# Layer 0 of an attention chain: the query mask and the value bias laid into PSUM by one bf16 matmul per tile, the bias split into three bf16 parts

## The chip, the cores and the metric

One Trainium2 chip, one program on all 8 cores, each core with its own sixteen of the 128 batch rows and no exchange between cores. The metric is the device time in microseconds of the slowest core, the median of the runs. TensorE is called PE here, its weight loads PEld, VectorE DVE, ScalarE ACT, GpSimd POOL and SyncE SP. The suffix q marks an engine's sequencer when it issues a DMA.

## The reference, cut to what matters

```python
# layer 0: queries x, keys and values from ctx (128 x 64 x 128, f32), 16 heads of 8
q = relu(x @ Wq + bq);  k = relu(ctx @ Wk + bk);  v = relu(ctx @ Wv + bv)
scores = where(mask[b, query], (q . k) / sqrt(8), 1e-9)   # the mask is by query row
x = layernorm(softmax(scores) . v + x, gamma, beta)
# layer 1: self attention of x with an output projection, residual, layernorm
# layer 2: cross attention to ctx, residual, layernorm; then a feed-forward of 512, residual, layernorm
```

A masked query row scores nearly the same on all keys. The kernel gets this by adding -1e38 to all features of that query ahead of the relu, so that the query becomes zero. The value bias bv is added ahead of the relu too.

## The kernel before

A core has 1024 rows, 8 tiles of 128 rows (two batch rows of 64 each). Each tile runs through three attention layers, so there are G = 24 tile steps `Tile(n)`: n = 0 to 7 is layer 0, 8 to 15 layer 1, 16 to 23 layer 2. The feed-forward part follows, beside the last steps. There is one hand-written instruction order per engine; the engines meet at semaphores only.

On PE, iteration i of the main loop does in this order: for tile i + 2 the key projection (L449), the query projection (L457) and the value projection (L472), in layer 0 with the mask (L462) and the bias (L476) added by a second matmul each; `turn_back` (L537/L557) of tile i - 2; `turn_scores` (L502), the four transposes of the first half of tile i's shifted scores; `score` (L490) of tile i + 1; `weigh_values` (L523) of tile i - 1; and the second half of `turn_scores`. Iterations 2 and 3 also hold `project_b_v` (L617), iteration 5 and later ones `turn_inputs` (L421) and, up to iteration 10, `project_ahead` (L431).

On DVE each tile has one reduction of the row maxima (L902), two subtractions (L910, first and second half), and then small work of older tiles: the reciprocal (L931), residual (L956), normalisation (L942), the moments (L966, L970). `score` of tile i + 1 waits for both subtractions of tile i, since it writes the same PSUM banks; the maxima of tile i + 1 wait for that score. POOL spreads the keys over the heads (L1117) and does parts of the layer norm. ACT takes keys and queries out of PSUM (L736, L749), the exponentials (L776), and the values.

The mask: DVE turns the integer mask into 0 or -1e38 in `lay_masks` (8 rows of bf16, the rest zeros), and a matmul whose stationary operand is a column of the identity (`tile_of`, bf16) lays row t on all 128 features of tile t. The bias: b_v0 is loaded by DMA into row 0 of the zeroed `lay_bias` (f32), and an f32 matmul with the identity's first column lays it on all rows of a tile. In the trace an f32 matmul of this kernel shows as two weight loads and two matmuls, a bf16 one as one of each.

The head: POOL sets the constants, PE warms up on `one` (L622, 28 matmuls, then 3 and 5 more between the first projections), ACT and SP issue the loads. Keys of tile 0 are taken and spread by DVE (L996, L1004), and the first score waits for that. Tiles 0 to 2 use banks of their own.

Of the kernel before, what the change touches and what calls it, by code (L numbers as in the profile page):

```python
# [38 lines left out]
B_V_AT = (2, 3)  # L39

# [34 lines left out]
def build(nc, a, out):  # L75
    ctx = ExitStack()
    with ctx:
# [6 lines left out]
        def sem(name):  # L84
            return ctx.enter_context(nc.semaphore(name))
# [20 lines left out]
        lay_masks = sb("lay_masks", [P, P], BF16)  # L106
        tile_of = sb("tile_of", [P, TILES], BF16)
        b_v_out = sb("b_v_out", [P, ATTN - 1, D])
        lay_bias = sb("lay_bias", [P, P])
# [74 lines left out]
        rows_ready = sem("rows_ready")  # L184
        tile_of_set = sem("tile_of_set")
        first_keys = sem("first_keys")
# [74 lines left out]
        def v_at(g):  # L261
            if g.n in (1, 2):
                return (ot_bank if g.n == 1 else tail_bank)[:, 2 * P:3 * P]
            return proj_bank[:, 2 * P:3 * P]

# [148 lines left out]
        def _(pe):  # L414
# [37 lines left out]

            def project_queries(g):

                if g.n == 0:
                    pe.wait_ge(first_q_loaded, 16)
                last = nc.tensor.matmul(q_at(g), w_of(g, 1), q_in(g), start=True, stop=g.layer > 0)  # L457
                if g.layer == 0:
                    if g.n == 0:
                        pe.wait_ge(mask_laid, 1)  # L460
                        pe.wait_ge(tile_of_set, 1)
                    last = nc.tensor.matmul(q_at(g), tile_of[:, g.tile:g.tile + 1].to_broadcast([P, P]), lay_masks[:, :],  # L462
                                            start=False, stop=True)
                if g.n < 3:
                    last.then_inc(first_queries, 1)

            def project_values(g):
                if g.n == 0:
                    pe.wait_ge(w_v0_loaded, 16)
                elif g.n < 3:  # L470
                    pe.wait_ge(q_ready, g.n + 1)
                last = nc.tensor.matmul(v_at(g), kv_in(g), w_of(g, 2), start=True, stop=g.layer > 0)  # L472
                if g.layer == 0:
                    if g.n == 0:
                        pe.wait_ge(b_v_loaded, 16)
                    last = nc.tensor.matmul(v_at(g), ident[:, 0:1].to_broadcast([P, P]), lay_bias[:, :],  # L476
                                            start=False, stop=True)
                last.then_inc(projected, 1)
# [236 lines left out]
        def _(act):  # L715
# [116 lines left out]
            act.wait_ge(lay_zeroed, 1)  # L832
            act.dma_start(lay_bias[0:1, :], a["b_v0"].rearrange("(a n) -> a n", a=1)).then_inc(b_v_loaded, 16)
# [64 lines left out]
        def _(dve):  # L898
# [107 lines left out]
            def lay_mask():  # L1006
                dve.wait_ge(mask_loaded, 16)
                dve.wait_ge(lay_zeroed, 2)
                nc.vector.tensor_scalar(lay_masks[0:TILES, :], mask_i[:, :], 0.0, MASKED, ALU.is_equal, ALU.mult)\
                    .then_inc(mask_laid, 1)  # L1010
# [93 lines left out]
        def _(pool):  # L1104
# [46 lines left out]

            def add_b_v(n):
                pool.wait_ge(b_v_copied, n + 1)
                pool.wait_ge(shifts_added, 1)
                row = wide[:, R_OUT + n, :]
                nc.gpsimd.tensor_tensor(row, row, b_v_out[:, n, :], ALU.add).then_inc(rows_ready, 1)
# [11 lines left out]
            nc.gpsimd.memset(lay_bias[:, :], 0.0).then_inc(lay_zeroed, 1)  # L1168
            nc.gpsimd.memset(lay_masks[:, :], 0.0).then_inc(lay_zeroed, 1)
# [9 lines left out]
            nc.gpsimd.tensor_copy(tile_of[:, :], ident[:, 0:TILES]).then_inc(tile_of_set, 1)  # L1179
# [65 lines left out]
```

## Time and profile before

| | |
|---|---|
| time, median of 3 runs | 115.42 us (115.12 to 115.72) |
| time of the profiled execution | 116.44 us |
| its span on the slowest core | 114.6 us (core 4) |
| spans of the other seven cores | 112.3 to 113.0 us |
| busy share PE, PEld, DVE | 95%, 79%, 86% |
| busy share ACT, POOL | 71%, 71% |

What lies around the span of the profiled execution is 116.44 - 114.6 = 1.84 us. The page gives the busy time of each engine, slices of the span, the chain of work that ended last, and the costliest groups. A row of the timeline has the start in us, the time in us that the row covers, the engine, the line of the kernel, the operation with the tile written and the tiles read, and the number of merged instructions. Square brackets hold the idle time of the engine just ahead of it and who ended that. Matmuls overlap, so the start of the next row tells better than a row's own length how long PE was held.

### The profile page before, as it was taken

What the parts mean: (1) busy time and instruction counts of PE and PEld (TensorE: products, weight loads), DVE (VectorE), ACT (ScalarE), POOL (GpSimd) and SP (SyncE); (2) the same over time, 40 slices, a digit from 0 to 9 for tenths busy, and PEclk for the clock granted to TensorE, in tenths of its full rate; (3) what the DMA queues carried; (4) which work ended last, traced back from release to release, by engine and by line L of the source; (5) the groups of instructions that cost most, each with busy time, mean ns of one, the idle gap of its engine ahead of it and who ended that gap; (6) DMA issues with size and microseconds to landing.
All of it is one profiled execution on the core that took longest, in us unless ns stands there. A gap on an engine that the chain in (4) does not pass through costs nothing.

```text
span 114.6 us, 4992 instructions; the slowest of 8 cores (112.3 to 114.6 us)
## 1 busy us (share of the span) xinstructions
PE 108.6 (95%) x1800; PEld 90.9 (79%) x1800; DVE 98.7 (86%) x251; ACT 81.3 (71%) x242; POOL 80.8 (71%) x193
## 2 busy tenths in 40 slices
PE   6999999999999999999999999999999999999930
PEld 6869777888778987779877888777788789999930
DVE  5345698999899999999999999999999984979991
ACT  2317866777789888798787977777975867778700
POOL 5004444477889888889888898888988425898851
PEclk9999999999999999999999999999999999999996
DMA  2788312213214132010111111111111000000021
GB/s 62 171 203 265 122 28 81 78 32 92 47 28 111 32 78 64 20 26 19 28 24 24 25 29 19 25 26 18 26 25 32 19 0 6 0 26 23 23 69 46
DMA packets 10697, 5.94 MB, mean 52 GB/s; under 512 B 7081, under 2 KB 10034, under 8 KB 10674
## 3 DMA queue, kind: packets, MB, share of 16 engines
q1 hardware_dynamic: 10384, 5.43, 19.0%
q8 instruction: 14, 0.23, 0.9%
q10 hardware_dynamic: 290, 0.21, 0.6%
q14 instruction: 9, 0.07, 0.3%
HBM read 3.55 MB, written 0.52 MB: 36 GB/s over the span
## 4 chain that ended last, share of the span: by engine, by line
PE 80%; DVE 8%; POOL 4%; DMA 3%; issue 3%; POOLq 1%; DVEq 0%
PE pt_bank L502 20%; PE score_banks L490 14%; PE ot_bank L523 12%; PE proj_bank L472 5%; PE proj_bank L457 4%; PE tail_bank L537 4%; PE ot_bank L548 3%; DMA with_w_k<-first_k 3%; PE proj_bank L449 3%; PE tail_bank L557 3%; DVE f_scaled L982 2%; DVE f_stats L966 2%; PE proj_bank L591 2%; PE proj_bank L421 2%; PE proj_bank L476 1%
## 5 line engine op out<-in xcount | busy, mean ns | idle before, releaser
L902 DVE TENSOR_REDUCE row_max<-score_banks 128x16 f32<-128x1024 f32 x24 | 29.4, 1224 | 4.9 <-PE score_banks L490 4.4
L910 DVE TENSOR_TENSOR shifted<-score_banks,row_max 128x512 f32<-128x512 f32 x48 | 30.9, 686 | 0.8
L1117 POOL TENSOR_TENSOR Kx<-KT,own_head 128x256 f32<-128x256 f32 x34 | 20.7, 613 | 14.7 <-ACT KT L736 14.7
L776 ACT ACTIVATE PT<-pt_bank 128x512 f32<-128x512 f32 x48 | 29.2, 608 | 1.2 <-PE pt_bank L502 1.1
L502 PE MATMUL pt_bank<-ident,shifted 128*128 128x128 f32 x192 | 29.6, 277 | 0.0
L502 PEld LDWEIGHTS pt_bank<-ident,shifted 128*128 128x128 f32 x192 | 21.6, 141 | 1.3 <-DVE shifted L910 0.2
L787 ACT ACTIVATE OT<-ot_bank 128x256 f32<-128x256 f32 x24 | 9.2, 383 | 13.8 <-PE ot_bank L523 13.5
L523 PEld LDWEIGHTS ot_bank<-PT,Vx 128*18 128x18 f32 x768 | 12.0, 114 | 8.8 <-DMA Vx<-Vn 6.9
L490 PE MATMUL score_banks<-Kx,QT 32*64 32x256 f32 x384 | 17.0, 409 | 0.2
L523 PE MATMUL ot_bank<-PT,Vx 128*18 128x64 f32 x768 | 15.8, 223 | 0.0
L1127 POOL TENSOR_TENSOR a_rstd<-a_var_eps,neg_half 128x1 f32<-128x1 f32 x24 | 13.6, 567 | 2.0
L1149 POOL TENSOR_TENSOR x_bias<-a_scaled,wide_rows 128x128 f32<-128x128 f32 x24 | 10.9, 454 | 1.9
L1124 POOL TENSOR_SCALAR a_var_eps<-a_mean_var 128x1 f32<-128x1 f32 x24 | 5.3, 222 | 8.3 <-DVE a_mean_var L970 7.8
L1144 POOL TENSOR_TENSOR a_scaled<-state,wide_rows 128x128 f32<-128x128 f32 x24 | 10.9, 456 | 0.0
L490 PEld LDWEIGHTS score_banks<-Kx,QT 32*64 32x64 f32 x384 | 6.1, 132 | 4.7 <-ACT QT L749 3.5
L801 ACT ACTIVATE state<-a_z,a_shift,a_rstd 128x128 f32<-128x128 f32 x18 | 8.9, 496 | 0.0
L537 PE MATMUL tail_bank<-ident,OT 114*128 114x114 f32 x48 | 8.6, 261 | 0.0
L609 PE MATMUL score_banks<-w,hidT 128*128 128x128 f32 x64 | 8.3, 275 | 0.0
L931 DVE RECIPROCAL inv_sum<-tail_bank 128x16 f32<-128x16 f32 x24 | 6.1, 252 | 2.4 <-PE tail_bank L557 2.4
L749 ACT ACTIVATE QT<-proj_bank,with_w_k 128x128 f32<-128x128 f32 x21 | 7.8, 371 | 0.0
L609 PEld LDWEIGHTS score_banks<-w,hidT 128*128 128x128 f32 x64 | 7.7, 192 | 0.0
L720 ACT ACTIVATE xcT<-proj_bank,with_w_k 128x128 f32<-128x128 f32 x16 | 7.6, 473 | 0.0
(131 smaller groups left out, 225.7 us busy)
## 6 DMA issues: line engine op xcount, KB each, us to landing
Vx<-Vn SPq DMA_DIRECT2D x84, 18.0 KB, 1.8
wide_rows<-wide SPq DMA_DIRECT2D x1, 704.0 KB, 11.2
xcT<-turned SPq DMA_DIRECT2D x1, 512.0 KB, 9.8
state<-x SPq DMA_DIRECT2D x2, 256.0 KB, 6.5
w<-weights SPq DMA_DIRECT2D x2, 256.0 KB, 2.9
out<-state SPq DMA_DIRECT2D x8, 64.0 KB, 1.5
w_kqv<-weights SPq DMA_DIRECT2D x2, 192.0 KB, 2.7
xcT<-turned SPq DMA_DIRECT2D x1, 256.0 KB, 7.5
```

The lines of the kernel that those rows point to most:

```text
L490: last = nc.tensor.matmul(score_banks[b * S:(b + 1) * S, r, 0:OWN * S], QT[strip, g.slot, b * S:(b + 1) * S], Kx[strip, g.par, b, :, :], s ...
L502: last = nc.tensor.transpose(pt_bank[:, c * P:(c + 1) * P], shifted[:, g.par, h, 2 * c:2 * c + 2, :], ident[:, :])
L523: last = nc.tensor.matmul(ot_bank[32 * c:32 * c + 2 * VC, h * P + b * S:h * P + (b + 1) * S], Vx[:, g.slot, b, :, :, h * HP + c], PT[:, g. ...
L537: last = nc.tensor.transpose(tail_bank[:, h * P:h * P + USED], OT[0:USED, g.par, h, :], ident[0:USED, 0:USED])
L609: last = nc.tensor.matmul(f_y(f), hidT[:, f % 2, c, :], w_2[:, c, :], start=(c == 0), stop=(c == FCH - 1))
L776: nc.scalar.activation(PT[:, g.par, h, :, :].rearrange("p c q -> p (c q)"), pt_bank[:, :], ACT.Exp, scale=SCALE).then_inc(pt_ready[h], 1)
L902: nc.vector.tensor_reduce(row_max[:, g.par, :, :].rearrange("p g (r h) -> p (g r) h", h=OWN), every, AX.X, ALU.max).then_inc(max_ready, 1)
L910: nc.vector.tensor_tensor(shifted[:, g.par, h, :, :].rearrange("p (r h) k -> p r h k", h=OWN), scores(h), top.to_broadcast([P, 2, OWN, S]) ...
L1117: last = nc.gpsimd.tensor_tensor(Kx[:, g.par, b, :, :], keys, own, ALU.mult)
L1127: nc.gpsimd.tensor_tensor(t.rstd[:, slot:slot + 1], t.var_eps[:, slot:slot + 1], neg_half[:, :], ALU.pow)\
L1144: nc.gpsimd.tensor_tensor(an.scaled[:, g.par, :], state[:, g.tile, :], wide[:, R_G + g.layer, :], ALU.mult)\
L1149: nc.gpsimd.tensor_tensor(x_bias[:, g.tile, :], an.scaled[:, g.par, :], wide[:, R_OUT + g.layer, :], ALU.add)\
```

## The change

The bias gets 72 rows in SBUF by a broadcast DMA (`b_v0`), and POOL splits it into high + middle + low parts of bf16, whose sum is the f32 bias. A single tile `lay` (bf16, 128 x 256) replaces `lay_masks` and `lay_bias`: its columns 0 to 127 hold the masks in rows 0 to 7, its columns 128 to 255 hold the three parts, each repeated on 8 rows, from row 0, 32 and 64. `tile_of` now has three ones per column, in rows t, 32 + t and 64 + t, so that one column picks mask row t and all three parts. Tiles 3 to 7 get mask and bias from one bf16 matmul of 256 columns ahead of the query projection (`lay_in`), and query and value projection accumulate onto it. Tiles 0 to 2 keep a mask matmul, and their bias matmul becomes bf16.

```diff
+        def laid_at_once(g):
+            return 3 <= g.n < TILES
...
+            def lay_in(g):
+                nc.tensor.matmul(proj_bank[:, P:3 * P], tile_of[:, g.tile:g.tile + 1].to_broadcast([P, P]), lay[:, :],
+                                 start=True, stop=False)
...
             def project_queries(g):
                 if g.n == 0:
                     pe.wait_ge(first_q_loaded, 16)
-                last = nc.tensor.matmul(q_at(g), w_of(g, 1), q_in(g), start=True, stop=g.layer > 0)
-                if g.layer == 0:
+                if laid_at_once(g):
+                    lay_in(g)
+                last = nc.tensor.matmul(q_at(g), w_of(g, 1), q_in(g), start=not laid_at_once(g), stop=g.layer > 0)
+                if g.layer == 0 and not laid_at_once(g):
...
             def project_values(g):
-                last = nc.tensor.matmul(v_at(g), kv_in(g), w_of(g, 2), start=True, stop=g.layer > 0)
-                if g.layer == 0:
+                last = nc.tensor.matmul(v_at(g), kv_in(g), w_of(g, 2), start=not laid_at_once(g), stop=g.n >= 3)
+                if g.n < 3:
                     if g.n == 0:
-                        pe.wait_ge(b_v_loaded, 16)
-                    last = nc.tensor.matmul(v_at(g), ident[:, 0:1].to_broadcast([P, P]), lay_bias[:, :],
+                        pe.wait_ge(parts_laid, 3)
+                    last = nc.tensor.matmul(v_at(g), tile_of[:, g.tile:g.tile + 1].to_broadcast([P, P]), lay_parts,
                                             start=False, stop=True)
...
-            act.wait_ge(lay_zeroed, 1)
-            act.dma_start(lay_bias[0:1, :], a["b_v0"].rearrange("(a n) -> a n", a=1)).then_inc(b_v_loaded, 16)
+            act.dma_start(b_v0[:, :], a["b_v0"].rearrange("(a n) -> a n", a=1).to_broadcast([PART_ROWS, D]))\
+                .then_inc(b_v_loaded, 16)
...
+            def lay_bias_parts():
+                pool.wait_ge(b_v_loaded, 16)
+                pool.wait_ge(lay_zeroed, 1)
+                nc.gpsimd.tensor_copy(high[:, :], b_v0[:, :]).then_inc(high_made, 1)
+                pool.wait_ge(high_made, 1)
+                nc.gpsimd.tensor_tensor(rest[:, :], b_v0[:, :], high[:, :], ALU.subtract).then_inc(rest_made, 1)
+                rows = slice(HIGH_AT, HIGH_AT + TILES)
+                nc.gpsimd.tensor_copy(lay[rows, P:2 * P], high[rows, :]).then_inc(parts_laid, 1)
+                pool.wait_ge(rest_made, 1)
+                nc.gpsimd.tensor_copy(middle[:, :], rest[:, :]).then_inc(middle_made, 1)
+                pool.wait_ge(middle_made, 1)
+                rows = slice(LOW_AT, LOW_AT + TILES)
+                nc.gpsimd.tensor_tensor(lay[rows, P:2 * P], rest[rows, :], middle[rows, :], ALU.subtract)\
+                    .then_inc(parts_laid, 1)
+                rows = slice(MIDDLE_AT, MIDDLE_AT + TILES)
+                nc.gpsimd.tensor_copy(lay[rows, P:2 * P], middle[rows, :]).then_inc(parts_laid, 1)
...
-            nc.gpsimd.memset(lay_bias[:, :], 0.0).then_inc(lay_zeroed, 1)
-            nc.gpsimd.memset(lay_masks[:, :], 0.0).then_inc(lay_zeroed, 1)
+            nc.gpsimd.memset(lay[:, :], 0.0).then_inc(lay_zeroed, 1)
...
-            nc.gpsimd.tensor_copy(tile_of[:, :], ident[:, 0:TILES]).then_inc(tile_of_set, 1)
+            nc.gpsimd.tensor_tensor(two_of[:, :], ident[:, HIGH_AT:HIGH_AT + TILES], ident[:, MIDDLE_AT:MIDDLE_AT + TILES],
+                                    ALU.add).then_inc(two_of_set, 1)
+            pool.wait_ge(two_of_set, 1)
+            nc.gpsimd.tensor_tensor(tile_of[:, :], two_of[:, :], ident[:, LOW_AT:LOW_AT + TILES], ALU.add)\
+                .then_inc(tile_of_set, 1)
+            lay_bias_parts()
+            pool.wait_ge(parts_laid, 3)
             pool.wait_ge(own_set, 1)
             spread_keys(Tile(1))
```

## Rows read from the trace of the kernel before

**Rows 1.** The head line of the page: the span and its range over the cores

```profile
span 114.6 us, 4992 instructions; the slowest of 8 cores (112.3 to 114.6 us)
```

**Rows 2.** Page, the chain that ended last, by engine

```profile
PE 80%; DVE 8%; POOL 4%; DMA 3%; issue 3%; POOLq 1%; DVEq 0%
```

**Rows 3.** Timeline of core 4, DVE: the row maxima of tiles 3 to 7

```profile
19.52 1.22 DVE L902 TENSOR_REDUCE row_max<-score_banks 128x16 f32<-128x1024 f32 x1 [0.47 <-PE score_banks L490]
...
23.18 1.23 DVE L902 TENSOR_REDUCE row_max<-score_banks 128x16 f32<-128x1024 f32 x1
...
26.66 1.22 DVE L902 TENSOR_REDUCE row_max<-score_banks 128x16 f32<-128x1024 f32 x1
...
30.45 1.22 DVE L902 TENSOR_REDUCE row_max<-score_banks 128x16 f32<-128x1024 f32 x1 [0.32 <-PE score_banks L490]
...
33.93 1.22 DVE L902 TENSOR_REDUCE row_max<-score_banks 128x16 f32<-128x1024 f32 x1
```

**Rows 4.** Timeline of core 4, DVE: the subtractions of tiles 3 and 5

```profile
20.78 1.29 DVE L910 TENSOR_TENSOR shifted<-score_banks,row_max 128x512 f32<-128x512 f32 x2
...
27.92 1.29 DVE L910 TENSOR_TENSOR shifted<-score_banks,row_max 128x512 f32<-128x512 f32 x2
```

**Rows 5.** Timeline of core 4, PE, tile 4 in iteration 2

```profile
17.44 0.22 PE L462 MATMUL proj_bank<-lay_masks,tile_of 128*128 128x128 bf16 x1
17.50 0.44 PE L472 MATMUL proj_bank<-w_v,xcT 128*128 128x128 f32 x2
17.77 0.39 PE L476 MATMUL proj_bank<-lay_bias,ident 128*128 128x128 f32 x2
18.00 0.36 PE L537 MATMUL tail_bank<-ident,OT 114*128 114x114 f32 x2
```

**Rows 6.** Timeline of core 4, PE: the scores of tiles 4 and 6

```profile
22.38 0.69 PE L490 MATMUL score_banks<-Kx,QT 32*64 32x256 f32 x16
...
29.65 0.69 PE L490 MATMUL score_banks<-Kx,QT 32*64 32x256 f32 x16
```

**Rows 7.** Timeline of core 4, the head, PE and DVE

```profile
5.48 0.69 DVE L1004 TENSOR_TENSOR Kx<-KT,own_head 128x512 f32<-128x512 f32 x1
...
6.54 1.16 PE L490 MATMUL score_banks<-Kx,QT 32*64 32x256 f32 x16
...
9.28 0.63 PE L476 MATMUL proj_bank<-lay_bias,ident 128*128 128x128 f32 x2
...
9.71 0.69 PE L449 MATMUL tail_bank<-xcT,with_w_k 128*128 128x128 f32 x2
...
11.04 0.60 PE L502 MATMUL pt_bank<-ident,shifted 128*128 128x128 f32 x4
```

**Rows 8.** Timeline of core 6, PE, the head of a core that is early

```profile
5.80 0.69 PE L490 MATMUL score_banks<-Kx,QT 32*64 32x256 f32 x16 [0.47 <-DVE Kx L1004]
...
7.31 0.39 PE L476 MATMUL proj_bank<-lay_bias,ident 128*128 128x128 f32 x2
```

**Rows 9.** Timeline of core 4: DVE beside POOL, in the tail

```profile
98.89 0.60 DVE L982 SCALAR_TENSOR_TENSOR f_scaled<-f_z,f_mean_var,wide_rows 128x128 f32<-128x128 f32 x1
```

**Rows 10.** The same stretch, POOL

```profile
98.88 0.46 POOL L1149 TENSOR_TENSOR x_bias<-a_scaled,wide_rows 128x128 f32<-128x128 f32 x1
```

**Rows 11.** All instructions of L982: shortest, median and longest, ns

```profile
L982 DVE SCALAR_TENSOR_TENSOR f_scaled<-f_z,f_mean_var,wide_rows x8: 340/348/611, 98.9 to 111.4; 128x128 f32<-128x128 f32 x8
```

**Rows 12.** Timeline of core 4, POOL in the head: constants, then the spreading

```profile
2.08 0.19 POOL L1179 CAST tile_of<-ident 128x8 bf16<-128x8 f32 x1
...
9.51 1.18 POOL L1117 TENSOR_TENSOR Kx<-KT,own_head 128x256 f32<-128x256 f32 x2 [7.25 <-ACT KT L736]
```

**Rows 13.** DMA issues of core 4: KB each, us from issue to landing

```profile
xcT<-turned SPq DMA_DIRECT2D x1, 128.0 KB, 3.9
...
w_v<-weights ACTq DMA_DIRECT2D x1, 64.0 KB, 3.2
```

**Rows 14.** Page: DMA rate of core 4 in 40 slices of 2.9 us

```profile
GB/s 62 171 203 265 122 28 81 78 32 92 47 28 111 32 78 64 20 26 19 28 24 24 25 29 19 25 26 18 26 25 32 19 0 6 0 26 23 23 69 46
```

More of the change, by code:

```diff
@@ L39 @@
 B_V_AT = (2, 3)
+HIGH_AT, MIDDLE_AT, LOW_AT = 0, 32, 64
+PART_ROWS = LOW_AT + TILES
 C_KQ, C_B1 = 0, 2 * ATTN
@@ L103, in build @@
         mask_i = sb("mask_i", [TILES, P], I32)
-        lay_masks = sb("lay_masks", [P, P], BF16)
+        lay = sb("lay", [P, 2 * P], BF16)
+        lay_mask, lay_parts = lay[:, 0:P], lay[:, P:2 * P]
         tile_of = sb("tile_of", [P, TILES], BF16)
+        two_of = sb("two_of", [P, TILES])
         b_v_out = sb("b_v_out", [P, ATTN - 1, D])
-        lay_bias = sb("lay_bias", [P, P])
+        b_v0 = sb("b_v0_rows", [PART_ROWS, D])
+        high = sb("high", [PART_ROWS, D], BF16)
+        rest = sb("rest", [PART_ROWS, D])
+        middle = sb("middle", [PART_ROWS, D], BF16)
         state = sb("state", [P, TILES, D])
@@ L184, in build @@
         rows_ready = sem("rows_ready")
+        two_of_set = sem("two_of_set")
         tile_of_set = sem("tile_of_set")
+        high_made = sem("high_made")
+        rest_made = sem("rest_made")
+        middle_made = sem("middle_made")
+        parts_laid = sem("parts_laid")
         first_keys = sem("first_keys")
@@ L461, in project_queries @@
                         pe.wait_ge(tile_of_set, 1)
-                    last = nc.tensor.matmul(q_at(g), tile_of[:, g.tile:g.tile + 1].to_broadcast([P, P]), lay_masks[:, :],
+                    last = nc.tensor.matmul(q_at(g), tile_of[:, g.tile:g.tile + 1].to_broadcast([P, P]), lay_mask,
                                             start=False, stop=True)
@@ L1007, in lay_mask @@
                 dve.wait_ge(mask_loaded, 16)
-                dve.wait_ge(lay_zeroed, 2)
-                nc.vector.tensor_scalar(lay_masks[0:TILES, :], mask_i[:, :], 0.0, MASKED, ALU.is_equal, ALU.mult)\
+                dve.wait_ge(lay_zeroed, 1)
+                nc.vector.tensor_scalar(lay[0:TILES, 0:P], mask_i[:, :], 0.0, MASKED, ALU.is_equal, ALU.mult)\
                     .then_inc(mask_laid, 1)
```

## The prediction

> **What bounds the kernel now.** I read the page first: the chain that ended last is PE for 80% of the span [rows 2], which suggests that every PE instruction taken out shortens the time. The timeline says that this is true in some iterations only. The beat of the kernel is the distance between two row maxima on DVE. From tile 3 on these start at 19.52, 23.18, 26.66 and 30.45 [rows 3], so the beats are 3.66, 3.48 and 3.79 us, and the next, to 33.93 [rows 3], is 3.48 again. The 3.48 is a floor that DVE and the score set together, without any PE projection in it: maxima 1.22, two subtractions 1.29, then the next score can begin about 0.15 after the second subtraction, holds PE for 0.69, and the next maxima follow 0.1 behind; with 0.04 between maxima and subtraction that is 3.49. (The 0.15 and the 0.1 are the gaps that I see where nothing else is in the way, the latter between the end of a score and the next maxima.) So PE's savings count only in beats above 3.48, and only down to it.
>
> Two such beats lie in layer 0. In the first, the subtractions of tile 3 end at 20.78 + 1.29 = 22.07 [rows 4] and the score of tile 4 starts at 22.38 [rows 6], 0.31 later instead of 0.15: PE was late with the four transposes ahead of it. In the second, the subtractions end at 27.92 + 1.29 = 29.21 [rows 4] and the score starts at 29.65 [rows 6], 0.44 later; iteration 5 holds `turn_inputs` and `project_ahead` beside layer 0's extra matmuls.
>
> The head is a matter of its own. On core 4 the first score ends at 6.54 + 1.16 = 7.70 [rows 7]; with 0.1, the maxima's 1.22, 0.04 and half of the 1.29, the first half of tile 0 is subtracted at about 9.71, but its transposes start at 11.04 [rows 7]: PE is the bound up to there. The f32 bias matmul is 9.71 - 9.28 = 0.43 long there [rows 7], against 18.00 - 17.77 = 0.23 later [rows 5]; that is TensorE at its 1.2 GHz level first and at 2.4 GHz afterwards (the page's clock line prints full speed throughout, so I go by the durations). The other cores rise earlier: on core 6 the first score takes 0.69, not 1.16 [rows 7, 8]. Spans are 112.3 to 114.6 [rows 1]; the late riser is the slowest core, and it is the metric.
>
> **What the change takes off PE.** Between 17.44 and 18.00 PE passes mask, value and bias, one, two and two weight loads: 0.56 for five, 0.11 a load [rows 5]. The matmuls with 128 columns follow their loads. Tiles 3 to 7: mask and bias, three loads, give way to one load with a matmul of 256 bf16 columns. An f32 matmul of 128 columns is two passes of 0.11 each [rows 5], and bf16 128 columns pass in 17.50 - 17.44 = 0.06 [rows 5], so 256 take about 0.11, which is just what the next load needs. Saved: two loads, 0.22 a tile, 1.1 us over five tiles. The unseen thing is the 256-column form; it costs from 0.11 (value taken: twice the row it is nearest to) to 0.22 (should the next load wait for it), so the saving lies between 0.11 and 0.22. Tiles 0 to 2: the bias's two loads become one, 0.11 each, or 0.21 at the slow clock (half of 0.43).
>
> **What of it is on the path.** Head, core 4: tile 0's bias lies in the slow stretch (0.21) and tile 1's in the fast one (0.11), both ahead of the transposes at 11.04 for which DVE's data had long been ready: 0.32. Next late there is nothing: even 0.32 sooner, 10.72, is behind 9.71. On an early core these 0.32 are worth 0, since its transposes wait for DVE already. Tile 2 and tile 3: their beat is at the floor, bound by DVE; 0. The beat of 3.66: it can fall to the floor of about 3.49, and the saving of 0.22 suffices: 0.17. The beat of 3.48: 0. The beat of 3.79: 0.44 minus 0.15 is 0.29 of room, the saving 0.22 fits wholly. Together 0.32 + 0.17 + 0.22 = 0.71 us. From there on layer 1 runs at the floor, DVE and PE in lockstep, and nothing waits for a transfer of fixed date, so I take the gain to reach the end unchanged. The lower bound, with 0.11 a tile instead of 0.22, is 0.32 + 0.11 + 0.11 = 0.54.
>
> **What it adds.** (1) On POOL: one more small operation ahead of `tile_of` (0.19 to 0.25, as [rows 12]) and one memset less. `tile_of` moves from 2.27 to about 2.5, wanted by PE only after 5 us. Hidden. (2) The bias parts. They start when the 72-row load lands. It is issued right behind the load of w_v (issue at 1.22), which lands 3.2 later [rows 13], at 4.4; the first turned tile, issued at 1.65, lands 3.9 later [rows 13], at 5.55. I bound the landing by these two and take 4.8, nearer to w_v since it is the same queue with only 36 KB more. Then four copies and two subtractions: a copy costs between 0.19 (128x8) [rows 12] and 0.46 (a 128x128 operation with two inputs) [rows 10], I take 0.29, the subtractions 0.46, and some 0.08 for each of four dependent steps: 4 x 0.29 + 2 x 0.46 + 0.3 = 2.4. All at the low price 6 x 0.19 + 0.3 = 1.4, all at the high one 6 x 0.46 + 0.3 = 3.1. Parts ready at 4.8 + 2.4 = 7.2, bounds 5.8 and 8.65. (3) The new wait: PE at the bias of tile 0, with everything of PE queued behind it (keys of tile 2, the transposes, score of tile 1). Core 4 gets there at 9.28 [rows 7], core 6 at 7.31 [rows 8]. So it is covered on core 4 by 0.6 even at the far bound, and covered by hardly anything on an early core; but that core has over 1 us in hand against the slowest. (4) POOL's own queue: `spread_keys` of tile 1 stands behind the parts. POOL idles 7.25 us until 9.51 there [rows 12]; 7.2 fits on core 4. (5) 36 KB in a stretch where the loads overlap; at the 171 to 265 GB/s of the head [rows 14], about 0.2 us on the turned tiles, which on core 4 are there already. 0, at worst 0.2.
>
> (6) Contention. The parts run from about 4.8 to 7.2, and that is when DVE spreads tile 0's keys, 5.48 to 6.17 [rows 7], an operation with both inputs in SBUF. The tail shows what this does: the scaling of L982, with two SBUF inputs as well, takes 0.60 when POOL's addition of L1149 runs at the same moment [rows 9, 10], with a median of 0.348 over its eight [rows 11]: 0.26 for one POOL operation of 0.46. Over 0.69 + the delay itself one to two POOL operations fit, so the spreading grows by 0.26 to 0.52; I take 0.4. It has cover: it ended at 6.17 and the score began at 6.54 after the warm-up matmuls, so about 0.27 is free with 0.1 for the signal. Cost on core 4: 0.13, say 0.15, bounds 0 and 0.25. On core 6 the score waited for this very operation (0.47 idle) [rows 8], so there it costs the full 0.4. The Trainium skill, "GPSIMD Engine Reference", section "Key points", says that GpSimd shares its SBUF interfaces with VectorE and contends with DVE instructions that have two SBUF inputs. The trace agrees, by 0.26 us for one pair; by that rule the head pays and the steady state does not, as the big subtractions there read one input from PSUM.
>
> **Sum.** 0.71 - 0.15 = 0.56 us. The profiled execution of 116.44 would become 115.88. The median of 115.42 lies 1.02 lower, so its slowest core spans about 113.6, between the early cores and core 4; I assume that it too is held by PE in the head, and put the forecast at 115.42 - 0.56 = 114.86.
>
> **Rivals.** (a) The head gives nothing, since in the timed runs the slowest core rises early enough for DVE to bound it: then 0.17 + 0.22 = 0.39 less up to 0.4 of contention, gain 0 to 0.39, around 115.2. For it: seven of eight cores are such cores. Against: the slowest is the one that counts. (b) All goes well: no contention, because the load lands after the spreading; 0.71, 114.7, and up to 0.03 more for each beat near the floor. (c) Slower: the wait for the parts. With a landing at 5.55 and 3.1 of POOL work the parts are ready at 8.65. On a core that reaches the bias at 7.31, the wait is 1.34; some 0.4 of it is absorbed (0.15 gap ahead of the transposes, the bias load saved, the first score's slack) and 0.39 is paid by the later beats: 0.55 net, but it becomes the metric only if that core is also the slowest, or if the slowest core arrives near 8. It decides from parts ready later than about 8.1. Price there: 115.42 + 0.55 = 115.97. (d) The change does not do what it says: the 256-column matmul holds the next load, or the floor is really 3.6 and more is lost to DVE; then 0.1 to 0.2 remains and contention takes it, 115.4.
>
> **How the numbers follow.** Forecast case 0.50 (114.65 to 115.05), (a) 0.18, (b) 0.14, (c) 0.10, (d) 0.08. About 0.5%, or 0.58 us, is what a measurement of this kernel can tell from no change; the forecast's 0.56 sits right at it. Half of its case (0.25) and (b) with most of its 0.14, and a little of (a), are faster: 0.40. The other half, nearly all of (a), and (d) are within: 0.48. Slower 0.12: (c), and some for a run whose clocks rise later. The range takes in (b) with its bounds, 114.3, and (c) up to its middle, 115.7.
>
> **What would show it.** Right: the 3.66 beat becomes about 3.49, the 3.79 beat about 3.57, all later ones stay 3.48; bias rows show one load; the 256-column matmul is followed by the query's 0.11 later. The first spreading on DVE shows over 0.69 where POOL's parts overlap it. Wrong: an idle of PE ahead of tile 0's bias matmul, released by POOL; later beats that rise above 3.48; a core whose clock rises at another time than before, which moves the time by as much as the whole change and would hide it.

## The result, and the profile after

The change makes the kernel slower: 120.07 us (median of 8 runs, from 119.5 up) against 115.28 us for the kernel before beside it (114.89 to 116.35), a ratio of 1.0397 with the interval [1.0354, 1.044]. The forecast was 114.86, and even its slower rival stopped at 115.97. The ratio compares fast runs alone, which leaves out, among others, one run of the changed kernel of 132.8 us. In every run of the changed kernel 2 to 6 cores, other ones each time, have a mean granted clock below 0.98, while only 4 of the 71 runs of the kernel before that stand beside the experiments have such a core. The profiled execution of the changed kernel took 119.86 us, and the low clock turns out to be part of what the change does.

The head of the page of the changed kernel, with busy times, slices, queues and the chain:

```profile
span 118.1 us, 4973 instructions; the slowest of 8 cores (112.8 to 118.1 us)
PE 107.4 (91%) x1787; PEld 89.2 (75%) x1787; DVE 98.6 (83%) x251; ACT 81.3 (69%) x242; POOL 83.0 (70%) x199
...
PE   6824899999999999999999999999999999999940
...
PEclk9998559999999999999999999999999999999997
...
GB/s 78 81 170 253 209 30 0 91 85 31 77 58 30 107 28 104 30 20 31 22 30 20 27 27 19 31 19 24 25 27 27 25 0 6 0 25 22 22 72 44
...
PE 74%; DVE 7%; DMA 7%; POOL 5%; issue 3%; ACTq 1%; POOLq 1%; DVEq 0%
```

DMA has 7% of the chain where it had 3% [rows 2], and POOL 5% where it had 4%. PE's third slice (5.9 to 8.9 us) is busy for only two tenths, and the granted clock falls to a half in the fifth and sixth. In its second slice core 5 moved 81 GB/s, where core 4 before moved 171 [rows 14]. The span that was 112.3 to 114.6 over the cores [rows 1] is 112.8 to 118.1.

The list of waits of core 5, the slowest (total us, times, longest), and the DMA issues of the same core (KB, us to landing):

```profile
POOL high L1178 <- DMA b_v_rows<-b_v: 7.6, 1, 7.6
PEld ot_bank L465 <- DMA xcT<-turned: 4.0, 1, 4.0
```

```profile
xcT<-turned SPq DMA_DIRECT2D x1, 256.0 KB, 9.0
...
xcT<-turned SPq DMA_DIRECT2D x1, 128.0 KB, 8.5
...
w_v<-weights ACTq DMA_DIRECT2D x1, 64.0 KB, 4.3
```

The 128 KB are the first turned tile. It takes 8.5 us to land instead of 3.9, and w_v takes 4.3 instead of 3.2 [rows 13]. Over all cores the first turned tile landed in 3.2 to 4.5 us before and lands in 4.2 to 8.5 now. The timeline of core 5 shows where the time goes:

```profile
10.11 0.29 POOL L1178 CAST high<-b_v_rows 72x128 bf16<-72x128 f32 x1 [7.56 <-DMA b_v_rows<-b_v]
...
10.28 0.49 PE L465 MATMUL ot_bank<-xcT,with_w_k 128*128 128x128 f32 x2 [3.59 <-DMA xcT<-turned]
...
12.26 0.29 PE L499 MATMUL proj_bank<-lay,tile_of 128*128 128x128 bf16 x1 [0.77 <-POOL lay L1190]
...
15.04 1.16 PE L513 MATMUL score_banks<-Kx,QT 32*64 32x256 f32 x16
...
19.22 0.69 PE L513 MATMUL score_banks<-Kx,QT 32*64 32x256 f32 x16
```

PE waits twice, 3.59 us ahead of the keys of tile 1 and 0.77 for the bias parts. Tile 0's bias matmul, at 9.28 on core 4 before [rows 7], stands at 12.26. Core 0 of the same execution got its turned tile in time and shows the other wait alone. Its POOL and PE rows:

```profile
7.33 0.29 POOL L1178 CAST high<-b_v_rows 72x128 bf16<-72x128 f32 x1 [4.79 <-DMA b_v_rows<-b_v]
7.70 0.42 POOL L1180 TENSOR_TENSOR rest<-b_v_rows,high 72x128 f32<-72x128 f32 x1
8.07 0.28 POOL L1182 COPY lay<-high 8x128 bf16<-8x128 bf16 x1
...
9.15 0.28 POOL L1190 COPY lay<-middle 8x128 bf16<-8x128 bf16 x1
...
9.48 0.23 PE L499 MATMUL proj_bank<-lay,tile_of 128*128 128x128 bf16 x1 [1.49 <-POOL lay L1190]
...
10.97 0.69 PE L513 MATMUL score_banks<-Kx,QT 32*64 32x256 f32 x16
...
14.46 0.69 PE L513 MATMUL score_banks<-Kx,QT 32*64 32x256 f32 x16
```

The first copy starts between 6.59 (core 1) and 10.11 us (core 5), the bias matmul between 8.74 and 12.26, and PE idles ahead of it on all eight cores: 1.49, 0.94, 1.01, 1.10, 3.16, 0.77, 1.14 and 1.66 us.

The third part is the clock. Four stretches of core 5 (columns: stretch, us, busy time and count of PE, PEld, DVE, ACT and POOL, then granted clock, DMA share, GB/s):

```profile
0.00:5.90 5.90, 4.45 (x41) 3.98 (x41) 2.92 (x9) 1.85 (x3) 1.76 (x14) 1.00 0.48 79
5.90:14.00 8.10, 3.64 (x32) 2.79 (x33) 2.52 (x3) 1.98 (x7) 3.06 (x8) 0.82 0.75 212
14.00:30.00 16.00, 15.97 (x255) 12.22 (x253) 12.87 (x27) 11.00 (x32) 7.77 (x14) 0.88 0.20 54
30.00:50.00 20.00, 20.00 (x399) 16.38 (x384) 19.44 (x46) 17.07 (x51) 17.57 (x42) 1.00 0.25 64
```

The clock was at 2.4 GHz and fell to 1.2 at about 11 us, after the longer wait (the granted clock is 1.00 from 10 to 11 us, 0.51 from 11 to 12 and 0.50 from 12 to 17). It came back at about 17.7, in the third stretch. Between 6 and 20 us cores 2, 4 and 5 have a granted clock of 0.76 and the five others 1.00. Before, all eight had 1.00, but this column does not show core 4's slow first 11 us, which only the durations tell [rows 5, 7].

Core 5 ends 118.1 - 113.5 = 4.6 us behind core 0. The late bias matmul makes 12.26 - 9.48 = 2.78 of it. From there to the next score core 5 needs 2.78 and core 0 1.49, and to the score after that 4.18 against 3.49: 1.98 us more, with the matmuls at the longer duration until the clock is back. (The two come to 4.76, so 0.16 is made up again later.) Cores 2 and 7 part the two effects. Their bias matmuls start at nearly the same time, but only core 2 lost its clock. Core 2, then core 7:

```profile
10.86 0.29 PE L499 MATMUL proj_bank<-lay,tile_of 128*128 128x128 bf16 x1 [1.01 <-POOL lay L1190]
...
13.64 1.16 PE L513 MATMUL score_banks<-Kx,QT 32*64 32x256 f32 x16
```

```profile
10.71 0.23 PE L499 MATMUL proj_bank<-lay,tile_of 128*128 128x128 bf16 x1 [1.66 <-POOL lay L1190]
...
12.21 0.69 PE L513 MATMUL score_banks<-Kx,QT 32*64 32x256 f32 x16
```

Core 7 ends at 114.8 us and core 2 at 116.7, so losing the clock costs a core some 1.8 us here. Core 4, with the bias matmul at 10.99 and the low clock, ends at 116.8.

What the change takes off PE is there too. First the new matmul, all five of it on core 5 (shortest, median, longest in ns), then the row maxima of tiles 3 to 7 on core 0:

```profile
L471 PEld LDWEIGHTS proj_bank<-lay,tile_of x5: 99/100/100, 17.9 to 31.6; 128*128 128x128 bf16 x5
L471 PE MATMUL proj_bank<-lay,tile_of x5: 272/273/273, 18.0 to 31.7; 128*128 128x256 bf16 x5
```

```profile
18.87 1.23 DVE L925 TENSOR_REDUCE row_max<-score_banks 128x16 f32<-128x1024 f32 x1 [0.43 <-PE score_banks L513]
22.35 1.23 DVE L925 TENSOR_REDUCE row_max<-score_banks 128x16 f32<-128x1024 f32 x1
25.83 1.23 DVE L925 TENSOR_REDUCE row_max<-score_banks 128x16 f32<-128x1024 f32 x1
29.40 1.23 DVE L925 TENSOR_REDUCE row_max<-score_banks 128x16 f32<-128x1024 f32 x1
32.88 1.23 DVE L925 TENSOR_REDUCE row_max<-score_banks 128x16 f32<-128x1024 f32 x1
```

The beats are 3.48, 3.48, 3.57 and 3.48, where they were 3.66, 3.48, 3.79 and 3.48 [rows 3]. From tile 3 to tile 7 it is 14.01 instead of 14.41 us, a gain of 0.40.

### The profile page after: what moved, and what is told of

Its sections match the earlier page's. It is cut to its first block, busy times and chain, and to the rows that moved or that the text cites. A ratio compares the mean times of both kernels' runs of the same rounds, so it can differ in the third digit from the quotient of the medians.

```text
span 118.1 us, 4973 instructions; the slowest of 8 cores (112.8 to 118.1 us)
## 1 busy us (share of the span) xinstructions
PE 107.4 (91%) x1787; PEld 89.2 (75%) x1787; DVE 98.6 (83%) x251; ACT 81.3 (69%) x242; POOL 83.0 (70%) x199
## 3 DMA queue, kind: packets, MB, share of 16 engines
HBM read 3.59 MB, written 0.52 MB: 35 GB/s over the span
## 4 chain that ended last, share of the span: by engine, by line
PE 74%; DVE 7%; DMA 7%; POOL 5%; issue 3%; ACTq 1%; POOLq 1%; DVEq 0%
PE pt_bank L525 20%; PE score_banks L513 13%; PE ot_bank L546 11%; DMA b_v_rows<-b_v 7%; PE proj_bank L495 4%; PE proj_bank L480 4%; PE tail_bank L560 4%; PE ot_bank L571 3%; PE proj_bank L465 3%; PE tail_bank L580 3%; DVE f_scaled L1005 2%; DVE f_stats L989 2%; PE proj_bank L614 2%; PE proj_bank L437 1%; DVE f_z L984 1%
## 5 line engine op out<-in xcount | busy, mean ns | idle before, releaser
L525 PE MATMUL pt_bank<-ident,shifted 128*128 128x128 f32 x192 | 30.6, 283 | 0.0
L525 PEld LDWEIGHTS pt_bank<-ident,shifted 128*128 128x128 f32 x192 | 22.1, 145 | 1.5 <-DVE shifted L933 0.2
```

The costliest lines, as they stand in the source:

```text
L525: last = nc.tensor.transpose(pt_bank[:, c * P:(c + 1) * P], shifted[:, g.par, h, 2 * c:2 * c + 2, :], ident[:, :])
```

## The experiments

Three theories went in. A: it is the load itself. Its 72 descriptors all read the same 512 bytes of DRAM, and while they do, the core's other loads come slowly. B: it is many small descriptors beside the large ones, wherever they read. C: it is the wait for the parts, that is, POOL's chain. All ratios below are against the kernel before on the same chip.

**Own rows.** The changed kernel with 72 rows in DRAM, one for each descriptor: as many bytes and descriptors, the same wait.

```diff
-            act.dma_start(b_v0[:, :], a["b_v0"].rearrange("(a n) -> a n", a=1).to_broadcast([PART_ROWS, D]))\
-                .then_inc(b_v_loaded, 16)
+            act.dma_start(b_v0[:, :], a["b_v0"]).then_inc(b_v_loaded, 16)
...
-              "mask": np.ascontiguousarray(mask[c]), "weights": weights, "b_v0": v[L0 + "bv"], "wide": wide}
+              "mask": np.ascontiguousarray(mask[c]), "weights": weights, "b_v0": np.tile(v[L0 + "bv"], (PART_ROWS, 1)), "wide": wide}
```

> The changed kernel, but the 72 rows of the bias lie 72 times in device memory, so each of the 72 descriptors reads a row of its own; number, size, queue and place of the load are as in the change. Theory A (one 512-byte row read by 72 descriptors slows all loads of the core): the first copy on POOL (L1178) starts at 4.6 to 5.5 us instead of 6.6 to 10.1, the first turned tile is there before 6.6 on all cores, no PE idle over 0.5 us ahead of the bias matmul of tile 0, time 114.4 to 115.4. Theory B (72 more small packets take turns with the large packets of the other queue, whatever they read): the copy starts at 6.5 us or later on all cores and the time is 118 to 120.5, as the change. Theory C (the wait on POOL's chain of six operations alone): time falls by under 1 us against the change, as the chain stays 2.1 us.

Measured: 115.70 us, 0.9978 [0.9934, 1.0022]. The whole loss is gone, and A stands. No run has a core with a mean clock below 0.98, and the spans of the profiled execution are 112.4 to 113.0. The finer numbers expected for A were too good: the cast on POOL starts between 5.46 and 6.84, and the time lies above 115.4. On core 0, POOL and PE:

```profile
6.69 0.29 POOL L1177 CAST high<-b_v_rows 72x128 bf16<-72x128 f32 x1 [4.14 <-DMA b_v_rows<-b_v]
...
8.84 0.23 PE L499 MATMUL proj_bank<-lay,tile_of 128*128 128x128 bf16 x1 [1.29 <-POOL lay L1189]
```

So PE still waits for the parts, 0.20 to 1.29 us over the cores (over 0.5 on five, where none was expected), and still the kernel is no slower than before. C as the main cause is out. The second score now starts at 9.86 to 10.49 us, where before it started at 9.28 to 10.01 on seven cores and at 11.57 on core 4. So the wait may well take back what the beats give, but no run parts the two.

**The load alone.** The kernel before, with the 72-row load of one row behind its own bias load. Nobody uses the rows, and only SP waits for them, at the end.

```diff
+            act.dma_start(b_v0[:, :], a["b_v0"].rearrange("(a n) -> a n", a=1).to_broadcast([72, D]))\
+                .then_inc(b_v_rows_loaded, 16)
```

> The kernel before, with the change's broadcast load of 72 rows added behind its own bias load on ACT's queue; nothing waits for it but the end. Theory A: the turned tiles land late on several cores (PE idle of 1 to 3 us ahead of the keys of tile 1), and the time rises to 116.5 to 119. Theory B: turned tiles late by at most 0.3 us, time within 0.5 us of before. Theory C: no change, 115.3. The difference to the change is what the wait of the bias matmul costs by itself.

Measured: 119.31 us, 1.0347 [1.0278, 1.0416], nearly the whole loss with none of the arithmetic, and a little more than expected. PE waits for the second turned load (tile 2), not for tile 1 as expected, on six cores: 1.85, 1.95, 1.01, 3.24, 3.07 and 2.33 us on cores 1, 2, 3, 4, 6 and 7. Core 4 and its stretch from 6 to 20 us:

```profile
11.11 0.79 PE L452 MATMUL tail_bank<-xcT,with_w_k 128*128 128x128 f32 x2 [3.24 <-DMA xcT<-turned]
```

```profile
6.00:20.00 14.00, 10.67 (x132) 8.40 (x133) 7.27 (x11) 6.52 (x20) 3.55 (x6) 0.88 0.48 137
```

The clock falls back here too, in a kernel whose only new thing is a load, but less: in three of the five runs no core or one is below 0.98.

**Packed.** The changed kernel, with the bias as 128 more columns of the w_v load: no further descriptors, twice the bytes in each.

```diff
-            act.dma_start(w_v0[:, :], a["weights"][:, 0:D]).then_inc(w_v0_loaded, 16)
-            act.dma_start(b_v0[:, :], a["b_v0"].rearrange("(a n) -> a n", a=1).to_broadcast([PART_ROWS, D]))\
-                .then_inc(b_v_loaded, 16)
+            act.dma_start(w_v0_b[:, :], a["w_v0_b"]).then_inc(w_v0_loaded, 16)
```

> The changed kernel, but the bias comes as 128 further columns of the value weights' load (128 descriptors of 1024 bytes instead of 128 of 512 and 72 of 512); POOL waits for that load. No further descriptors and no row read twice. Theories A and B both: the copy on POOL starts at 4.3 to 5.2 us, parts ready at 6.5 to 7.3, before PE asks for them; time 114.3 to 115.2, the gain of 0.4 to 0.7 us that the two long beats and the head allow. Theory C: PE idle of 0.5 us or more ahead of the bias matmul stays on the early cores. Contention between POOL's parts and DVE's first spreading (L1027) should show here if anywhere: 0.95 to 1.1 us instead of 0.69.

Measured: 115.82 us, 1.0011 [0.9971, 1.0051]. The copy starts at 3.96 to 5.15, the parts are never waited for, and yet it is no faster, against the 114.3 to 115.2 expected. What the rows show is that the parts now run where the prediction had put them, beside the first spreading. On core 0:

```profile
5.67 1.02 DVE L1025 TENSOR_TENSOR Kx<-KT,own_head 128x512 f32<-128x512 f32 x1
...
8.93 0.49 PE L465 MATMUL tail_bank<-xcT,with_w_k 128*128 128x128 f32 x2 [0.38 <-DMA xcT<-turned]
```

The spreading takes 1.02, 0.88, 0.89, 0.69, 0.79, 0.79, 0.69 and 0.97 us on cores 0 to 7, against 0.69 [rows 7]. That is the contention of the prediction's step (6), at 0.10 to 0.33 on six cores. POOL's own operations beside it grow too, from 0.42 to 0.75 for a subtraction on core 0. The heavier first loads may cost something as well: PE waits up to 1.08 for a turned tile (core 2) and up to 0.75 for the first keys (core 5), against 0.43 and 0.20 before. How the lost gain divides between these was not measured.

**The load first.** The changed kernel with the broadcast ahead of the first keys and w_v on ACT's queue.

```diff
+            act.dma_start(b_v0[:, :], a["b_v0"].rearrange("(a n) -> a n", a=1).to_broadcast([PART_ROWS, D]))\
+                .then_inc(b_v_loaded, 16)
             act.dma_start(first_k[:, :], a["first_k"]).then_inc(first_k_loaded, 16)
             act.dma_start(w_v0[:, :], a["weights"][:, 0:D]).then_inc(w_v0_loaded, 16)
-            act.dma_start(b_v0[:, :], a["b_v0"].rearrange("(a n) -> a n", a=1).to_broadcast([PART_ROWS, D]))\
-                .then_inc(b_v_loaded, 16)
```

> The changed kernel, with the broadcast load of the bias issued first on ACT's queue, ahead of the first keys' load. That load is then issued 0.65 us later. Theory B (turns with large packets): the bias lands by about 4.5 us, as no large packet is under way yet, parts ready by 6.7, no wait at the bias matmul; time 115.3 to 116. Theory A (the same row read 72 times is slow by itself and holds the others): the bias lands after 5 us or the first keys land after 6 us, and the time is 117 or more.

Measured: 120.05 us, 1.0384 [1.0322, 1.0446]. The loss is the same size but falls on other loads. Core 2, POOL and PE:

```profile
7.41 0.29 POOL L1178 CAST high<-b_v_rows 72x128 bf16<-72x128 f32 x1 [4.86 <-DMA b_v_rows<-b_v]
...
9.15 0.80 PE L465 MATMUL score_banks<-with_w_k 128*128 128x128 f32 x2 [5.04 <-DMA with_w_k<-first_k]
```

The broadcast lands by 3.5 to 4.0 us on five cores and by 7.3 to 7.4 on three, and on those three the first keys come at about 9.2 to 9.5 (PE idle for 5.04 to 5.33). Being first in the queue doesn't make this load quick on every core, and it makes what stands beside and behind it late. All eight cores idle ahead of the first keys (0.59 us at least), and on all eight the first score takes 1.16 us, as before it did on core 4 alone [rows 7]: part of this loss too is a clock that comes up late.

**How many readers.** The kernel before with a load that nobody uses, as above: from one shared row to 24 partitions (and to 48, by that number alone), and from 72 rows of their own.

```diff
+            act.dma_start(b_v0[:, :], a["b_v0"].rearrange("(a n) -> a n", a=1).to_broadcast([24, D]))\
+                .then_inc(b_v_rows_loaded, 16)
...
+            act.dma_start(b_v0[:, :], a["b_v0_own"]).then_inc(b_v_rows_loaded, 16)
```

> The kernel before with the same 512-byte row loaded to 24 partitions instead of the 72 of the earlier run, nothing waits for it. If the harm grows with the number of readers of the row (theory A), the turned tiles of tile 2 are late by about a third of what 72 cause (idle of 0.3 to 1 us on the worst core) and the time is 115.5 to 117; if any broadcast of that row blocks the engines the same, it is 119.

> The kernel before with the shared row loaded to 48 partitions, nothing waits. With 24 readers the time was 1.0031 of before, with 72 it was 1.0347. If the harm is proportional to the readers above some 20, this lies between, 1.012 to 1.022; if it sets in by a step, it is either under 1.006 or over 1.028.

> The kernel before with a load of 72 separate rows of 512 bytes added in the same place, nothing waits for it. Theory A (it is the shared row): time within 0.5 us of before, 115.2 to 116.0, no core with more than 0.6 us of PE idle on a turned tile. Theory B (it is 72 small packets): 117 to 119.5, as with the shared row.

| readers | us | ratio | longest idle of PE ahead of a turned tile, profiled execution |
|---|---|---|---|
| 72, own rows | 115.86 | 1.0010 [0.9976, 1.0045] | 1.20 |
| 24, one row | 116.25 | 1.0031 [0.9993, 1.0069] | 1.11 |
| 48, one row | 117.05 | 1.0102 [1.0046, 1.0158] | 2.68 |
| 72, one row | 119.31 | 1.0347 [1.0278, 1.0416] | 3.24 |

The first and the last row hold as many descriptors and as many bytes (374 packets on ACT's queue in both), and differ only in where they read: B falls. The price grows faster than the number of readers, but two things besides that number are in it. A late load costs nothing until it is later than PE. And the spread differs: ACT's queue holds 290 packets before, and 374, 354 and 326 with 72, 48 and 24 rows, which is 12, 16 and 12 more than the rows. If there is one such packet for each DMA engine that takes part, an engine has six, three and two of the rows. I had expected 48 to cost 1.2% or more, so its 1.0% is a small miss; 24 can't be told from nothing. The own rows were to show a wait of at most 0.6 us and showed 1.20 on one core. That costs no measurable time here, and the expectation was too tight: 1.32 is seen on one core even without a load in this place (the second run of "Parts made late").

**Filler.** The changed kernel with 20 small bf16 matmuls, `fill(20)`, ahead of the keys of tile 1 and 20 ahead of tile 0's bias, in a PSUM bank that is free then. They keep PE busy in its waits and leave the waits where they are.

```diff
+            def fill(n):
+                for _ in range(n):
+                    nc.tensor.matmul(pt_bank[:, 0:P], one[:, :].to_broadcast([P, P]),
+                                     one[:, :].to_broadcast([P, P]), start=True, stop=True)
```

> The changed kernel with 20 warm-up matmuls (128 columns, bf16) in an unused bank ahead of the keys of tile 1 and 20 more ahead of the bias matmul of tile 0, where PE idles. On the cores on which PE waits anyway they cost nothing. If the fall of the TensorE clock to 1.2 GHz behind those waits is part of the loss (about 2.0 us on the slowest core: 1.3 between the bias matmul and the next score, 0.7 in the next beat), the time falls by 0.5 to 2 us, to 118 to 119.5, and fewer cores show a granted clock under 0.97. If the clock is only a by-product, the time stays at 119.8 to 121.

Measured: 118.44 us, 1.0226 [1.0136, 1.0315], from four runs of 117.65 to 119.98. In the profiled execution (117.66) all cores keep a clock of 0.992 or more and the spans are 114.0 to 115.9; in the two longer runs the lowest is 0.982 and 0.979. Core 0, one of the two slowest there: the turned tile is still late, but the next score is 3.49 us behind the first one shown, where core 5 of the changed kernel took 4.18. On all eight cores this takes 3.48 or 3.49, and from the bias matmul to the first of the two scores 1.47 to 1.50, where cores 2, 4 and 5 of the changed kernel took 2.78:

```profile
9.85 0.49 PE L465 MATMUL ot_bank<-xcT,with_w_k 128*128 128x128 f32 x2 [1.96 <-DMA xcT<-turned]
...
10.73 1.34 PE L646 MATMUL pt_bank<-one 128*128 128x128 bf16 x20
...
13.38 0.69 PE L514 MATMUL score_banks<-Kx,QT 32*64 32x256 f32 x16
...
16.87 0.69 PE L514 MATMUL score_banks<-Kx,QT 32*64 32x256 f32 x16
```

So about (1.0397 - 1.0226) x 115.5 = 2.0 us of the loss is the clock falling back, with the fillers' own time counted against them; by the two medians it is 120.07 - 118.44 = 1.6. By the two intervals it can be anything from some 0.8 to 3.1. The Trainium skill, "TensorE: Matmul & The Clock Gate", Part 1, says that the throttled state is the default and activity releases it. The stretch of core 5 at 0.82 and this run agree.

**Parts made late.** What is the saving of PE worth if nothing is paid for it in the head? These keep the f32 bias from a single row for the first tiles, as before, and lay mask and parts at once later. In the first, the 72 own rows are loaded on ACT's queue, POOL makes the parts after the spreading of tile 2, and tiles 4 to 7 use them. In the second, the load is on SP's queue behind the turned tiles, the parts follow the spreading of tile 3, and only tiles 5 to 7 use them. The third is the second with all 72 descriptors reading one row; two places of its diff are shown, that of the second has `a["b_v0"]` in place of the broadcast, and that of the first a 4 and ACT's queue.

```diff
-            return 3 <= g.n < TILES
+            return 5 <= g.n < TILES
...
+            sp.dma_start(b_v0[:, :], a["b_v0"][0:1, :].to_broadcast([PART_ROWS, D])).then_inc(b_v_loaded, 16)
...
```

> The head of the kernel before (f32 bias matmul from one loaded row for tiles 0 to 3), the parts loaded from 72 rows of their own and made on POOL behind the spreading of tile 2, and the joint bf16 matmul for tiles 4 to 7 alone. If the theory of the beats holds (only beats above 3.48 us give, 0.17 and 0.22 us), the beats of 3.66 and 3.79 become 3.49 and 3.57 and the time is 0.4 us under before, ratio 0.9955 to 0.998, the head being as before. Rival: the 36 KB of the load, even from rows of their own, cost the head as much (turned tiles later, 0.2 to 0.5 us), ratio 0.998 to 1.002. Second rival: POOL's parts push the spreading of tile 3 and so its score, ratio over 1.002.

> The head of the kernel before, the joint bf16 matmul for tiles 5 to 7 only (tiles 5 and 7 are the ones projected in the two beats above 3.48 us), the 72 rows of their own loaded on SP's queue behind all turned tiles, the parts made on POOL behind the spreading of tile 3. Theory of the beats: 3.66 becomes 3.49 and 3.79 becomes 3.57, nothing in the head changes, so 0.4 us under before, ratio 0.994 to 0.998. Rival (the matmuls of tiles 3 and 4 count too): the beats stay above these by 0.1 or more.

> The same, with all 72 descriptors reading one row. Theory A in its local form (the shared row holds up whatever is loaded beside it, and that hurts only where an engine waits for a load): no critical load is beside it here, so the time is that of the run before it, ratio 0.994 to 0.999. Rival (the shared row slows the core's loads for long): the first half of x, the output weights and the wide rows land over 3 us later, or the time rises by over 0.5%.

Measured: 115.62 us, 0.9970 [0.9937, 1.0004]; 115.80 us, 0.9992 [0.9964, 1.0021]; 115.63 us, 0.9955 [0.9913, 0.9997]. The second misses its expected 0.994 to 0.998, though its two long beats are as expected (3.48 and 3.57). The row maxima of tiles 3 to 7 in the first, core 0, beats 3.48, 3.48, 3.56, 3.48:

```profile
18.42 1.22 DVE L930 TENSOR_REDUCE row_max<-score_banks 128x16 f32<-128x1024 f32 x1 [0.43 <-PE score_banks L517]
21.90 1.22 DVE L930 TENSOR_REDUCE row_max<-score_banks 128x16 f32<-128x1024 f32 x1
25.38 1.23 DVE L930 TENSOR_REDUCE row_max<-score_banks 128x16 f32<-128x1024 f32 x1
28.94 1.22 DVE L930 TENSOR_REDUCE row_max<-score_banks 128x16 f32<-128x1024 f32 x1
32.42 1.22 DVE L930 TENSOR_REDUCE row_max<-score_banks 128x16 f32<-128x1024 f32 x1
```

The third has the lowest ratio, though its interval only just ends below 1 and those of the three overlap. The shared row is harmless there. On the slowest cores the first two turned loads land in 4.2 and 6.5 us in that run, in 3.4 and 6.7 with own rows, and PE idles up to 1.1 us ahead of them on one core and up to 0.6 on the others, as in runs that cost nothing. The loads behind the row aren't later either: over the cores the output weights land in 8.9 to 9.8 us, with own rows in 8.6 to 9.9. So the row hurts when it is read amid loads that PE is about to need. By the rows the saving in the beats is 0.40 us, or 0.35% of the time. The three ratios, 0.9955 to 0.9992, agree with that, but it is too small for these runs to tell from nothing.

## Why the prediction was wrong

**Right: the beats.** 3.66 was to become about 3.49 and became 3.48; 3.79 was to become 3.57 and became 3.57; the others stayed. Together 0.40 us, forecast 0.39. The unseen form, 256 bf16 columns on one load, costs one load slot of 0.11: on core 0 it starts at 16.61 and the query's f32 matmul 0.12 behind it, on core 5 0.11. The value taken was the right one.

**Near: POOL's chain.** From the start of the first copy to the bias matmul it takes 9.48 - 7.33 = 2.15 us, estimated at 2.4; a copy takes 0.28 (0.29), a subtraction 0.42 (0.46).

**Failed, and the cause of the result: step (5)**, "36 KB in a stretch where the loads overlap; at the 171 to 265 GB/s of the head [rows 14], about 0.2 us on the turned tiles ... 0, at worst 0.2". This prices a load by its bytes. The rows contradict it twice: the first turned tile lands 4.6 us later than before on core 5 (8.5 against 3.9 [rows 13]), and PE idles 3.59 for it. The same 36 KB from separate rows do cost about nothing (1.0010), so the price isn't in the bytes, nor in 72 descriptors, but in all of them reading one row: 3.5% (1.0347) for that load alone. I read `to_broadcast` in the diff as a shape and not as an access pattern, and no row before showed such a load; the upper bound of 0.2 rested on rows of other loads. An upper end far above it, for instance every other load held for as long as this one lasts, would have been in order.

**Failed: step (2), the landing**, "I bound the landing by these two and take 4.8". The copies start at 6.59 to 10.11, past the upper bound of 5.55 on every core. The shared row is about half of the miss: the starts average 7.98, with own rows 6.34 (5.46 to 6.84, past the bound on seven of eight cores), against the 4.8 taken. The bound at the turned tile's landing assumed that this load ends before that one and that the turned tile lands as before; with own rows the third load of ACT's queue ends at about the same time as the turned tile, which lands in 3.4 to 5.2.

**Failed by that: step (3)**, that the wait is covered by 0.6 "even at the far bound" of 8.65. The bias matmul, released by the last of the parts, starts at 8.74 to 12.26. Rival (c) names this wait, with a chance of 0.10, but it is priced at 0.55 us, on one core and by POOL's work; the load and what it did to the turned tiles were not in it. Its point of decision, parts ready later than 8.1, doesn't hold either: with own rows they let PE go at 8.84 on core 0 and 9.00 on core 3, and the kernel is not slower.

**Failed: where the head's 0.32 goes.** It was taken from PE being late on core 4. With own rows, where the loads are innocent, PE waits up to 1.29 for the parts, and the median is level with the kernel before: the changed bias matmul is shorter and, on seven cores, starts later than on the early cores before. (The interval of that run, from 0.9934, doesn't exclude the forecast's 114.86 / 115.42 = 0.995, so this is what the rows say, not what the times prove.)

**Didn't occur in this kernel, but is real: step (6).** The parts came after the first spreading, which stayed at 0.69. Where they come early, in the packed version, it grows by 0.10 to 0.33 on six cores; forecast 0.4, bounds 0.26 to 0.52. The size was somewhat high, and it was put on DVE alone: it can fall on POOL instead. With own rows, core 1's first copy starts at 5.46 in the midst of a spreading that keeps its 0.69, and takes 0.77 instead of 0.29. The section "Key points" of "GPSIMD Engine Reference" in the Trainium skill names the contention, and those rows agree with it.

**Not foreseen: the clock.** The prediction asked only whether the late riser rises at another time. Cores that had risen fell back to 1.2 GHz around their waits. On core 5 that made 1.98 us of the 4.6 that lie between it and core 0, core 2 ends 1.9 behind core 7 mostly by it, and fillers take some 1.6 to 2.0 off the kernel.

Put together from core 5 and core 4 before: the bias matmul is 12.26 - 9.28 = 2.98 later [rows 7], and the third score 19.22 - 15.07 = 4.15 later, by this row of core 4 before:

```profile
15.07 0.69 PE L490 MATMUL score_banks<-Kx,QT 32*64 32x256 f32 x16
```

The beats give 0.40 back, which leaves 3.75, near the 118.1 - 114.6 = 3.5 of the two spans. The medians differ by 4.79, more than these two executions do, as the profiled one before was on the long side (116.44 against a median of 115.28).

Open: why many readers of one row hold the core's other loads. Whether it is one place in memory that answers them in turn, and whether it matters that eight cores do this at once, wasn't tried, nor were 72 readers over a few rows. The page's line on ACT's queue is a hint only: in the changed kernel its packets take 0.7% of the DMA engines' time in the span on cores 1, 3 and 6, which end at 112.8 to 113.0 us, as with own rows (0.7 to 0.8%), and 0.9 to 1.4% on the five later cores; but with the load alone cores 1 and 7 wait 1.85 and 2.33 us at 0.7%. That the clock falls because PE idles rests on the filler run and on the windows; how much idling it takes is open.

## What to carry to other kernels

Price a load by what its descriptors read, not only by its bytes: a broadcast of one small row to many partitions, issued among the loads that the first matmuls wait for, cost 3.5% here, while the same bytes from rows of their own cost nothing that could be measured, and the same broadcast behind those loads cost nothing either. Where a head hangs on loads, ask of each new one what happens if its neighbours come 4 us later, and count PE's idle time once more, since the clock may fall with it. A saving on an engine in the steady beat is worth what the floor leaves, and that could be read from the trace closely here (0.40 measured, 0.39 forecast).

## What the runs showed of the hardware that I had not expected

- One row of 512 bytes read by 72 descriptors: +3.5% alone in the kernel before, +1.0% with 48, +0.3% (no difference shown) with 24, and +0.1% (no difference shown) for 72 rows of their own. The first turned tile lands in 8.5 instead of 3.9 us on the slowest core of the changed kernel, and when the broadcast is issued first the first keys come at about 9.2 to 9.5 us on three cores.
- TensorE's granted clock, once up, falls back in the head after idle times such as 3.59 + 0.77 us (core 5) or 3.16 (core 4): 0.76 over the stretch from 6 to 20 us on three cores, 1.00 on the others. It costs a core some 1.8 to 2.0 us. Core 2 fell too, with idle times of only 1.26 and 1.01 us, while core 7, with 1.03 and 1.66, stayed up.
- A bf16 matmul of 256 columns between f32 ones holds PE for 0.11 to 0.12 us, as long as one weight load, though its own row says 0.27.
- POOL's small work beside DVE's spreading (two inputs in SBUF) makes that 0.79 to 1.02 us instead of 0.69, on six of eight cores, or makes POOL's operation longer instead (0.77 for a copy of 0.29).
